# The normalisation behind an attention's output projection, done group by group in the same stage with gamma and beta on Pool

## The chip, the core and the metric

The kernel runs on one core of one Trainium2 chip. Five engines work from their own instruction queues and meet only at semaphores: TensorE (PE; PEld is its weight load), VectorE (DVE), ScalarE (ACT), GpSimd (POOL) and SyncE (SP), which here only starts DMA transfers. The metric is the device time of one execution in microseconds; before the change the median of three runs is 6043.5 us (6042.69 to 6044.06).

## The reference, cut to what matters

The whole model is a graph attention network of two layers, a mixture of experts, a second graph network and a second mixture of experts over 6250 rows of 256 numbers. The change touches the end of each of the two attention layers:

```python
def _ga_layer(h, src, dst, Wq, Wk, Wv, Wo, g, b):
    ...
    agg = jax.ops.segment_sum(msg, dst, num_segments=n).reshape(n, H * DV)
    out = agg @ Wo
    return _layer_norm(out + h, g, b)     # (x - mu) * rsqrt(var + eps) * g + b, along the 256
for l in range(2):
    h = _ga_layer(h, src, dst, Wq[l], Wk[l], Wv[l], Wo[l], ln_g[l], ln_b[l])
```

`agg` is the sum of messages divided by the sum of the weights, head by head; `out` is one product with a 256x256 matrix; then each row is normalised, multiplied by gamma (`ln_g`) and shifted by beta (`ln_b`).

## The kernel before, in words

Rows lie in 50 tiles of 128 rows (`NT`), taken two at a time: 25 groups (`GROUPS2`). The program is a row of stages. Each stage is a block in which every engine has its own list of instructions; at its end the semaphores are cleared and all engines meet (line 149, `all_engine_barrier`), so no instruction of the next stage starts before the last one of this stage is done. Within a stage the order on each engine is the order in which the code is written; nothing reorders it.

`attention_out` is the projection. For group g: DVE multiplies the sums by the reciprocals of the weights (`norm`, line 1570, both inputs in SBUF, 128x512), PE transposes the four 128x128 blocks (`flip`, line 511), ACT copies them out of PSUM (line 1526), PE multiplies by Wo (eight matmuls, line 1550), DVE adds the product in PSUM to the old rows `h` in `rows_a` (line 1583; SP has loaded them, line 1501), and DVE takes the row statistics of the two tiles (`row_stats`, line 404). In body g DVE does norm(g+2), add(g), statistics(g); PE does flip(g+1), then the product of g. DVE, PE, ACT and SP run these bodies in hardware loops of two bodies (`groups`, `groups_ahead`), the last few written out. Pool has nothing to do in this stage.

`layer_norm` is the next stage. SP loads gamma and beta, each to all 128 partitions (lines 455 and 456). DVE works out mean and variance of all 50 tiles in seven small instructions (lines 418 to 429, 128x50), ACT takes the square root (line 487, with the load of its function table), DVE the reciprocal and the bias (lines 432 and 433). Then ACT normalises tile by tile (line 492, 50 instructions) and DVE multiplies by gamma and adds beta, five tiles at a time (lines 478 and 479, 128x1280, ten of each). Small dependent instructions go through `Chain`: each is waited for by its own engine before the next one starts.

Of the kernel before, what the change touches and what calls it, by code (L numbers as in the profile page):

```python
# [62 lines left out]
def bc(ap, shape):  # L63

    return ap.broadcast_to(shape)
# [1411 lines left out]
    return ap.rearrange("(a n) -> a n", a=1).broadcast_to([P, ap.shape[0]])  # L1477


def attention_out(c, wo, name, x=None):  # L1480
# [5 lines left out]
    inv = c.scores[:, 2560:2560 + NT * H]  # L1486
    with Semaphores(nc) as s:
# [5 lines left out]
        zeroed, x_loaded, taken = sem("zeroed"), sem("x_loaded"), sem("stats")  # L1493
        with nc.Block() as block:
            @block.sync
            def _(sp):
                sp.dma_start(w, wo.rearrange("(k p) n -> p k n", p=P)).then_inc(loaded, 16)

                def reload(g, parity):
                    to = c.rows_a[:, bass.ds(g * 2 * D, 2 * D)].rearrange("p (t d) -> p t d", t=2)  # L1500
                    sp.dma_start(to, c.h_dram[bass.ds(g * 2 * P, 2 * P), :].rearrange("(t p) d -> p t d", p=P)
                                 ).then_inc(h_loaded[parity], 16)

                def body(g, parity, ahead):
# [15 lines left out]
            def _(a):  # L1520
                a.sem_inc(copied, 2)

                def body(g, parity, last):
# [31 lines left out]
            def _(v):  # L1555
# [7 lines left out]
                do = Chain(v, step)  # L1563
                do(v.tensor_scalar(inv3, z, 1e-9, None, ALU.add))
                do(v.reciprocal(inv, inv))

# [10 lines left out]
                def body(g, parity, ahead):  # L1577
# [953 lines left out]
def build(nc, x, src, dst, L0_gnn_Wq, L0_gnn_Wk, L0_gnn_Wv, L0_gnn_Wo, L0_gnn_ln_g, L0_gnn_ln_b, L0_gnn_w1, L0_gnn_b1,  # L2531
# [3 lines left out]
    with ExitStack() as ctx:  # L2535
# [3 lines left out]
        with ExitStack() as memory:  # L2539
# [73 lines left out]
```

## Time and profile before

| | |
|---|---|
| median of 3 runs | 6043.5 us |
| profiled execution, its own time | 6044.03 us |
| its span, first to last instruction | 6042.2 us |
| PE / DVE / ACT / POOL busy, share of the span | 74% / 65% / 34% / 47% |
| mean granted TensorE clock | 0.877 of full speed |
| projection of layer 0, layer 1 | 1530.60 to 1601.78, 2988.20 to 3062.02 us |
| normalisation of layer 0, layer 1, to the first transfer of the next stage | 1601.78 to 1640.03, 3062.02 to 3100.70 us |

The shares are means over stages with different limits; in the two stretches that matter here PE is either the busiest engine or idle altogether. In rows of the timeline the first column is the start in us from the beginning of the span, the second the time in us, then engine, line, operation, output<-inputs, shape and how many instructions were merged into the row; in brackets stands how long the engine was idle before it and what ended that.

### The profile page before, as it was taken

Reading aid. Unit: us, or ns where it says so; the run is one execution under the profiler, and the core shown is the slowest. Engines: PE = TensorE matmul, PEld = TensorE weight load, DVE = VectorE, ACT = ScalarE, POOL = GpSimd, SP = SyncE. Lnnn points to the kernel's source line nnn. Section 1 sums busy time; section 2 is a strip of 40 time slices with the busy share of each in tenths; the row PEclk is TensorE's granted clock in tenths of the full one; section 3 lists DMA queues with packets and bytes.
Section 4 is the critical chain, followed back from the end, with each engine's and each line's share of the span. In section 5 each row is a group of like instructions: output and inputs, shape, how many; then the busy total and the mean of one; then the engine's idle time right before and its main releaser. Section 6 shows DMA issues by size and latency. Waiting matters only on the chain. (4 is left out here: it accounts for less than half of the span.)

```text
span 6042.2 us, 94692 instructions
## 1 busy us (share of the span) xinstructions
PE 4482.7 (74%) x23232; PEld 3406.8 (56%) x23437; DVE 3914.2 (65%) x7196; ACT 2030.0 (34%) x4756; POOL 2834.4 (47%) x2751
## 2 busy tenths in 40 slices
PE   0779999999589999999859769364555555356996
PEld 0656666666476666666649769353334333334553
DVE  6678888888668888888666656795444444742332
ACT  0145555555315555555433323320000000223332
POOL 0077777775027777777300010006777777153332
PEclk6899999999799999999979889697777777558998
DMA  6466666665346666666420030012333333133333
GB/s 93 160 197 200 190 192 189 191 192 154 95 145 201 196 191 189 192 190 191 126 67 0 0 109 0 6 37 88 104 104 104 104 104 104 46 123 85 54 54 82
DMA packets 357897, 732.26 MB, mean 121 GB/s; under 512 B 73235, under 2 KB 205225, under 8 KB 357377
## 3 DMA queue, kind: packets, MB, share of 16 engines
q0 software_dynamic: 194912, 575.52, 33.9%
q1 hardware_dynamic: 156372, 143.87, 8.6%
q10 hardware_dynamic: 6350, 9.60, 0.5%
q8 instruction: 137, 2.24, 0.1%
q14 instruction: 126, 1.03, 0.1%
HBM read 627.96 MB, written 107.19 MB: 122 GB/s over the span
## 5 line engine op out<-in xcount | busy, mean ns | idle before, releaser
L1009 POOL DMA_INDIRECT rows_a<-kv_scratch,att_idx x848 | 862.5, 1017 | 887.7 <-ACT att_idx L1046 642.7
L752 POOL DMA_INDIRECT rows_a<-k_scratch,sage_sum_idx x832 | 795.7, 956 | 855.9 <-issue 851.1
L1009 POOL DMA_INDIRECT rows_c<-kv_scratch,att_idx x816 | 877.9, 1076 | 268.5 <-issue 242.2
L1467 PE MATMUL ps<-rows_a 128*128 128x258 f32 x1664 | 607.0, 529 | 470.3 <-DMA rows_a<-k_scratch,sage_sum_idx 305.8
L1147 PE MATMUL ps<-attention_rows_b,att_work 128*128 x3328 | 847.8, 395 | 52.5 <-DVE att_work L1255 36.5
L1066 ACT ACTIVATE attention_rows_b<-ps x1664 | 649.3, 390 | 589.0 <-PE ps L1161 409.7
L1467 PEld LDWEIGHTS ps<-rows_a 128*128 128x128 f32 x1664 | 417.3, 262 | 659.7 <-DVE sage_rows_b L1445 413.0
L1445 DVE TENSOR_TENSOR sage_rows_b<-sage_rows_b,ps 128x258 f32 x832 | 353.1, 424 | 560.9 <-PE ps L1467 365.8
L1147 PEld LDWEIGHTS ps<-attention_rows_b,att_work 128*128 128x128 f32 x3328 | 596.4, 191 | 166.7 <-issue 92.1
L1161 PE MATMUL ps<-rows_a,att_work 128*128 128x264 f32 x1696 | 515.3, 430 | 62.9 <-issue 51.8
L1161 PE MATMUL ps<-rows_c,att_work 128*128 128x264 f32 x1632 | 504.6, 429 | 36.3 <-issue 29.8
L1260 DVE TENSOR_REDUCE att_work<-att_work 128x32 f32<-128x1024 f32 x416 | 508.2, 1222 | 14.3
L1052 ACT ACTIVATE att_work<-ps,att_one_col 128x512 f32<-128x512 f32 x416 | 284.9, 685 | 308.1 <-remote 278.5
L736 ACT ACTIVATE sage_sum_idx<-src_idx 128x8 uint32 (+1 forms) x106 | 22.0, 208 | 1050.2 <-PE ps L1467 1035.6
L1161 PEld LDWEIGHTS ps<-rows_a,att_work 128*128 128x128 f32 x1696 | 257.3, 191 | 173.9 <-issue 107.9
L2524 POOL DMA_INDIRECT token_sums<-rows_a,exp_token x106 | 164.1, 1548 | 390.4 <-DVE rows_a L2495 325.9
L1164 PE MATMUL ps<-att_zeros 128*128 128x1 bf16 x1664 | 279.9, 168 | 54.5 <-ACT attention_rows_b L1066 45.1
L1651 ACT ACTIVATE ffn_raw<-ps,ffn_b 128x256 f32<-128x256 f32 x400 | 190.0, 475 | 370.8 <-PE ps L592 370.8
L1161 PEld LDWEIGHTS ps<-rows_c,att_work 128*128 128x128 f32 x1632 | 244.9, 189 | 116.6 <-issue 67.5
L1164 PEld LDWEIGHTS ps<-att_zeros 128*128 128x128 bf16 x1664 | 161.7, 97 | 241.3 <-issue 202.0
L1255 DVE TENSOR_TENSOR att_work<-ps,rows_a 128x1024 f32<-128x1024 f32 x212 | 257.7, 1215 | 58.6 <-PE ps L1147 40.2
L1058 ACT ACTIVATE att_work<-ps,att_one_col 128x512 f32<-128x512 f32 x416 | 282.5, 679 | 9.4 <-PE ps L1138 9.2
(402 smaller groups left out, 9335.6 us busy)
## 6 DMA issues: line engine op xcount, KB each, us to landing
kv_scratch<-rows_c SPq DMA_DIRECT2D x100, 256.0 KB
slot_in<-rows_c SPq DMA_DIRECT2D x1, 13674.0 KB
rows_a<-slot_in SPq DMA_DIRECT2D x106, 129.0 KB, 2.1
rows_a<-kv_scratch,att_idx POOLq DMA_INDIRECT x848
rows_a<-k_scratch,sage_sum_idx POOLq DMA_INDIRECT x832, 2.8
rows_c<-kv_scratch,att_idx POOLq DMA_INDIRECT x816
h_scratch<-rows_a SPq DMA_DIRECT2D x2, 6400.0 KB
rows_a<-h_scratch SPq DMA_DIRECT2D x50, 256.0 KB
```

The lines of the kernel that those rows point to most:

```text
L752: pool.indirect_dma_start(ring[:, slot, 0:D], None, table, bass.IndirectOffsetOnAxis(ap=idx[:, slot:slot + 1], axis=0)).then_inc(landed[sl ...
L1009: pool.indirect_dma_start(r.halves[h][:, u, 0:KV], None, c.kv_dram[:, :], bass.IndirectOffsetOnAxis(ap=idx[:, slot:slot + 1], axis=0)).the ...
L1052: a.activation(r.st[n % 2].rearrange("p i n -> p (i n)"), c.ps[:, ST_PS:ST_PS + 512], ACT.Relu, bias=c.one_col[:, 0:1], scale=-1.0).then_i ...
L1058: a.activation(r.s[n % 2].rearrange("p i n -> p (i n)"), c.ps[:, S_PS:S_PS + 512], ACT.Relu, bias=c.one_col[:, 0:1], scale=-1.0).then_inc( ...
L1066: a.activation(c.rows_b[:, bass.ds(at[u], QW)], c.ps[:, bass.ds(in_bank(c, at[BATCH + u]), QW)], ACT.Copy).then_inc(copied, 1)
L1147: mm = pe.matmul(c.ps[:, u * D:(u + 1) * D], r.st[n % 2][:, u, :], c.rows_b[:, QW:][:, bass.ds(at[u], D)], start=True, stop=True)
L1161: pe.matmul(c.ps[:, bass.ds(in_bank(c, at[u]), QW)], r.s[n % 2][:, u, :], rows[:, u, D:SLOT], start=False, stop=True, skip_group_check=Tru ...
L1164: pe.matmul(c.ps[:, bass.ds(in_bank(c, at[BATCH + u]), 1)], c.zeros[:, :], c.zeros[:, 0:1], start=True, stop=True)
L1255: v.tensor_tensor(r.prod.rearrange("p (i n) -> p i n", i=BATCH), c.ps[:, 0:BATCH * D].rearrange("p (i n) -> p i n", i=BATCH), r.batch(n)[: ...
L1260: v.tensor_reduce(r.score[n // 4 % ROUND].rearrange("p (h i) -> p i h", h=H)[:, j:j + BATCH, :], r.prod.rearrange("p (i h k) -> p i h k", ...
L1445: v.tensor_tensor(to, to, ps, ALU.add).then_inc(added, 1)
L1467: mm = pe.matmul(c.ps[:, to:to + nw], s_buf[:, q, u, :], rhs, start=True, stop=True)
```

## The change

The stage `layer_norm` behind each projection goes. Its work is put into the block of the projection by a class `NormTail`. Statistics are turned into scale and bias in chunks of four groups (eight tiles): the seven small DVE instructions follow the statistics of groups 3, 7, 11, 15, 19, 23 and, for the last group alone, 24. Two bodies after each chunk ACT takes the square root and DVE reciprocal and bias. ACT normalises group g-7 in body g, behind its copy of g; when the bodies are over it does the two last roots and then the last seven groups. Pool multiplies by gamma and adds beta, one group (128x512) at a time, as soon as ACT has normalised its two tiles. Each Pool instruction waits for the one before it. SP loads gamma and beta ahead of Wo and of the rows. The bodies of ACT and DVE are now written out 25 times (`each_group`); those of PE and SP stay in loops.

```diff
+def each_group(eng, body):
+    for g in range(GROUPS2):
+        body(g, g % 2, min(2, GROUPS2 - 1 - g))
+
+class NormTail:
+    CHUNK = 4
+    ROOT_LAG, APPLY_LAG = 2, 7
...
+    def load(self, sp, gamma, beta):
+        sp.dma_start(self.gb, row_bc(gamma)).then_inc(self.loaded, 16)
+        sp.dma_start(self.bb, row_bc(beta)).then_inc(self.loaded, 16)
...
+    def variances(self, v, do, k):
+        c, (a, b) = self.c, self.cols(k)
+        v.wait_ge(self.taken, b)
...
+        do(v.tensor_tensor(mean, st[:, 1, :], st[:, 4, :], ALU.add))
+        do(v.tensor_scalar(mean, mean, 0.5, None, ALU.mult))
+        do(v.tensor_tensor(tmp, st[:, 1, :], st[:, 4, :], ALU.subtract))
+        do(v.tensor_tensor(tmp, tmp, tmp, ALU.mult))
+        do(v.tensor_tensor(rstd, st[:, 2, :], st[:, 5, :], ALU.add))
+        do(v.scalar_tensor_tensor(rstd, tmp, D / 4.0, rstd, ALU.mult, ALU.add))
+        do(v.tensor_scalar(rstd, rstd, 1.0 / D, LN_EPS, ALU.mult, ALU.add))
+        v.sem_inc(self.var_ready, 1)
+    def scales(self, v, do, k):
...
+        v.wait_ge(self.rooted, k + 1)
+        do(v.reciprocal(c.rstd[:, a:b], c.rstd[:, a:b]))
+        do(v.scalar_tensor_tensor(c.nbias[:, a:b], c.mean[:, a:b], -1.0, c.rstd[:, a:b], ALU.mult, ALU.mult))
+        v.sem_inc(self.scaled, 1)
+    def root(self, a, k):
...
+        a.wait_ge(self.var_ready, k + 1)
+        a.activation(self.c.rstd[:, lo:hi], self.c.rstd[:, lo:hi], ACT.Sqrt).then_inc(self.rooted, 1)
+    def apply(self, a, g):
+        a.wait_ge(self.scaled, g // self.CHUNK + 1)
+        for t in (2 * g, 2 * g + 1):
+            rows = self.c.rows_a[:, t * D:(t + 1) * D]
+            a.activation(rows, rows, ACT.Identity, bias=self.c.nbias[:, t:t + 1],
+                         scale=self.c.rstd[:, t:t + 1]).then_inc(self.normed, 1)
...
+    def gain_and_shift(self, pool):
+        pool.wait_ge(self.loaded, 32)
+        do = Chain(pool, self.made)
+        for g in range(GROUPS2):
+            shape = [P, 2, D]
+            rows = rows3(self.c.rows_a)[:, 2 * g:2 * g + 2, :]
+            pool.wait_ge(self.normed, 2 * g + 2)
+            do(pool.tensor_tensor(rows, rows, bc(self.gb.unsqueeze(1), shape), ALU.mult))
+            do(pool.tensor_tensor(rows, rows, bc(self.bb.unsqueeze(1), shape), ALU.add))
...
             @block.sync
             def _(sp):
+                tail.load(sp, gamma, beta)
                 sp.dma_start(w, wo.rearrange("(k p) n -> p k n", p=P)).then_inc(loaded, 16)
...
                     a.activation(rows_t[:, parity], c.ps[:, parity * 512:parity * 512 + 512], ACT.Copy).then_inc(copied, 1)
-                groups(a, body)
+                    tail.scalar_after(a, g)
+                each_group(a, body)
...
                         row_stats(v, c, c.rows_a, g * 2 + u, taken)
-                groups_ahead(v, body)
-                v.wait_ge(taken, NT)
+                    tail.vector_after(v, tail_do, g)
+                each_group(v, body)
...
-                    attention_out(c, L0_gnn_Wo[l], f"out{l}", x if l == layers - 1 else None)
-                    layer_norm(c, c.rows_a, c.rows_a, f"ln_l{l}", True, L0_gnn_ln_g[l], L0_gnn_ln_b[l])
+                    attention_out(c, L0_gnn_Wo[l], f"out{l}", L0_gnn_ln_g[l], L0_gnn_ln_b[l], x if l == layers - 1 else None)
```

How the instructions stand on DVE shows in its queue. This is the loop of the projection before (`ISA` and `REGISTER_ALU` rows are address work of the loop; 1570 is norm, 1583 the add, 404 the statistics):

```order
-L1569 REGISTER_ALU
-L1570 ISA x2
-L1570 TENSOR_TENSOR layer_scores<-attention_rows_b,layer_scores 128x512
-L1583 ISA
-L1583 TENSOR_TENSOR rows_a<-rows_a,ps 128x512
-L404 ISA
-L404 BN_STATS stats<-rows_a 128x6
-L404 ISA
-L404 REGISTER_ALU
-L404 BN_STATS stats<-rows_a 128x6
```

Behind the statistics comes the norm of a later group, with address work between. After the change this stands on DVE at the end of body 3 and the beginning of body 4 (1675 is now norm, 1688 the add, 1510 to 1516 are the seven instructions of the chunk):

```order
+L404 BN_STATS stats<-rows_a 128x6 x2
+L1510 TENSOR_TENSOR mean<-stats 128x8
+L1511 TENSOR_SCALAR mean<-mean 128x8
+L1512 TENSOR_TENSOR small<-stats 128x8
+L1513 TENSOR_TENSOR small<-small 128x8
+L1514 TENSOR_TENSOR rstd<-stats 128x8
+L1515 SCALAR_TENSOR_TENSOR rstd<-small,rstd 128x8
+L1516 TENSOR_SCALAR rstd<-rstd 128x8
+L1675 TENSOR_TENSOR layer_scores<-attention_rows_b,layer_scores 128x512
+L1688 TENSOR_TENSOR rows_a<-rows_a,ps 128x512
```

The address work is gone, and the seven instructions stand between the statistics of group 3 and norm(6), on which PE's next flip but one depends. On ACT this is the end of the stage after the change (1630 is the copy, 1529 the root, 1535 the normalisation of a tile):

```order
+L1630 ACTIVATE layer_scores<-ps 128x512
+L1535 ACTIVATE rows_a<-rows_a,nbias,rstd 128x256 x2
+L1529 ACTIVATE rstd<-rstd 128x8
+L1529 ACTIVATE rstd<-rstd 128x2
+L1535 ACTIVATE rows_a<-rows_a,nbias,rstd 128x256 x14
+L1593 UNCONDITIONAL_BRANCH
```

Fourteen tiles, the last seven groups, stand behind the root of the last chunk, which needs the statistics of the last group.

## Rows read from the trace of the kernel before

**Rows 1.** Busy time by stretch: us, then each engine, PEclk, DMA share, GB/s

```profile
1530.60:1601.78 71.18, 60.15 (x300) 48.80 (x300) 54.16 (x102) 14.93 (x25) 0.00 (x0) 0.95 0.33 96
1601.78:1640.03 38.25, 0.00 (x0) 0.00 (x0) 32.06 (x29) 26.22 (x52) 0.00 (x0) 0.55 0.02 7
2988.20:3062.02 73.82, 59.67 (x300) 48.47 (x300) 54.46 (x103) 14.91 (x25) 0.00 (x0) 0.95 0.57 179
3062.02:3100.70 38.68, 0.00 (x0) 0.00 (x0) 32.06 (x30) 26.22 (x52) 0.00 (x0) 0.51 0.03 7
```

**Rows 2.** Timeline of layer 0's normalisation stage, all engines

```profile
1602.72 0.36 SPq L455 DMA_DIRECT2D layer_scores<-in_L_gnn_ln_g_dram  x1
...
1602.76 0.25 DVE L418 TENSOR_TENSOR mean<-stats 128x50 f32<-128x50 f32 x1 [0.98 <-PEq L149]
...
1603.13 0.43 SPq L456 DMA_DIRECT2D layer_scores<-in_L_gnn_ln_b_dram  x1
...
1604.32 0.19 DVE L429 TENSOR_SCALAR rstd<-rstd 128x50 f32<-128x50 f32 x1
1604.60 0.24 ACT L487 ACTIVATE rstd<-rstd 128x50 f32<-128x50 f32 x1 [0.60 <-DVEq L430]
1604.88 0.47 DVE L432 RECIPROCAL rstd<-rstd 128x50 f32<-128x50 f32 x1 [0.37 <-ACT rstd L487]
...
1605.97 24.69 ACT L492 ACTIVATE rows_a<-rows_a,nbias,rstd  x50 [1.12 <-DVEq L434]
...
1637.64 1.49 DVE L479 TENSOR_TENSOR rows_a<-rows_a,layer_scores 128x1280 f32<-128x1280 f32 x1
1640.03 0.38 SPq L635 DMA_DIRECT2D rows_c<-in_L_gnn_Wq_dram  x1
```

**Rows 3.** Timeline of DVE in the projection's loop, layer 0: add to add

```profile
1555.46 0.68 DVE L1583 TENSOR_TENSOR rows_a<-rows_a,ps 128x512 f32 x1
...
1560.54 0.68 DVE L1583 TENSOR_TENSOR rows_a<-rows_a,ps 128x512 f32 x1
```

**Rows 4.** Timeline of PE over the same two bodies

```profile
1555.60 0.66 PE L511 MATMUL ps<-ident,layer_scores 128*128 128x128 f32 x4 [0.54 <-DVE layer_scores L1570]
1556.09 1.89 PE L1550 MATMUL ps<-layer_scores 128*128 128x256 f32 x8
1557.82 0.60 PE L511 MATMUL ps<-ident,layer_scores 128*128 128x128 f32 x4
```

**Rows 5.** Timeline of DVE behind the loop, where the bodies are written out

```profile
1594.68 0.75 DVE L404 BATCH_NORM_STATS2 stats<-rows_a  x2
1595.35 0.67 DVE L1570 TENSOR_TENSOR layer_scores<-attention_rows_b,layer_scores 128x512 f32<-128x512 f32 x1
1595.95 0.68 DVE L1583 TENSOR_TENSOR rows_a<-rows_a,ps 128x512 f32<-128x512 f32 x1
1596.66 0.75 DVE L404 BATCH_NORM_STATS2 stats<-rows_a 128x6 f32<-128x256 f32 x2
```

**Rows 6.** Timeline of DVE: a narrow instruction, and a wide reciprocal

```profile
1531.13 2.65 DVE L1565 RECIPROCAL layer_scores<-layer_scores 128x400 f32<-128x400 f32 x1
...
2516.61 0.16 DVE L1314 TENSOR_TENSOR att_work<-att_work 128x1 f32<-128x1 f32 x1
```

**Rows 7.** Timeline of ACT: the copy of group 7, layer 0

```profile
1553.45 0.60 ACT L1526 ACTIVATE layer_scores<-ps 128x512 f32<-128x512 f32 x1 [1.57 <-PE ps L511]
```

**Rows 8.** Pool's instructions by shape: xcount, busy us, mean ns, idle before

```profile
L173 POOL IOTA iota_n<- 128x128 f32 x1 | 0.2, 233 | 0.4 <-PEq L170 0.4
...
L175 POOL IOTA iota_p<- 128x1 f32 x1 | 0.1, 121 | 0.0
```

**Rows 9.** Timeline of POOL in the attention of layer 1

```profile
2500.93 0.95 POOL L1009 DMA_INDIRECT rows_c<-kv_scratch,att_idx  x1 [0.30 <-issue]
2502.18 1.85 POOL L1009 DMA_INDIRECT rows_c<-kv_scratch,att_idx  x1 [0.30 <-issue]
```

**Rows 10.** Timeline of DVE over the same time

```profile
2500.86 1.22 DVE L1260 TENSOR_REDUCE att_work<-att_work 128x32 f32<-128x1024 f32 x1
2501.99 2.35 DVE L1269 TENSOR_TENSOR rows_a<-rows_a 128x1024 f32<-128x1024 f32 x2
```

**Rows 11.** Line 1269 over the whole span: duration ns min/median/max

```profile
L1269 DVE TENSOR_TENSOR rows_a<-rows_a x212: 1212/1217/1221, 355.3 to 2975.2; 128x1024 f32<-128x1024 f32 x106
```

More of the change, by code:

```diff
@@ L1477, in row_bc, with __init__, cols, vector_after @@
     return ap.rearrange("(a n) -> a n", a=1).broadcast_to([P, ap.shape[0]])
-def attention_out(c, wo, name, x=None):
+def each_group(eng, body):
[4 more added lines that the diff above has]
+    ROOT_LAG, APPLY_LAG = 2, 7
+    def __init__(self, c, s, name, taken, gb, bb, add_to=None):
+        self.c, self.taken, self.gb, self.bb, self.add_to = c, taken, gb, bb, add_to
+        self.chunks = -(-GROUPS2 // self.CHUNK)
+        self.loaded, self.step, self.var_ready, self.rooted, self.scaled, self.normed, self.made, self.affine = (
+            s.sem(f"{name}_{n}") for n in ("gain", "tail_step", "var", "root", "scaled", "normed", "made", "affine"))
+    def load(self, sp, gamma, beta):
+        sp.dma_start(self.gb, row_bc(gamma)).then_inc(self.loaded, 16)
+        sp.dma_start(self.bb, row_bc(beta)).then_inc(self.loaded, 16)
+    def cols(self, k):
+        return k * self.CHUNK * 2, min((k + 1) * self.CHUNK * 2, NT)
+    def variances(self, v, do, k):
+        c, (a, b) = self.c, self.cols(k)
+        v.wait_ge(self.taken, b)
+        st = c.stats[:, a * 6:b * 6].rearrange("p (t k) -> p k t", k=6)
+        mean, rstd, tmp = c.mean[:, a:b], c.rstd[:, a:b], c.small[:, a:b]
+        do(v.tensor_tensor(mean, st[:, 1, :], st[:, 4, :], ALU.add))
[7 more added lines that the diff above has]
+    def scales(self, v, do, k):
+        c, (a, b) = self.c, self.cols(k)
+        v.wait_ge(self.rooted, k + 1)
[3 more added lines that the diff above has]
+    def root(self, a, k):
+        lo, hi = self.cols(k)
+        a.wait_ge(self.var_ready, k + 1)
[6 more added lines that the diff above has]
+                         scale=self.c.rstd[:, t:t + 1]).then_inc(self.normed, 1)
+    def vector_after(self, v, do, g):
+        if g % self.CHUNK == self.CHUNK - 1 or g == GROUPS2 - 1:
+            self.variances(v, do, g // self.CHUNK)
+        k = (g - self.CHUNK + 1 - self.ROOT_LAG) // self.CHUNK
+        if (g - self.CHUNK + 1 - self.ROOT_LAG) % self.CHUNK == 0 and k >= 0:
+            self.scales(v, do, k)
+        if g == GROUPS2 - 1:
+            for k in range(self.chunks):
+                if k * self.CHUNK + self.CHUNK - 1 + self.ROOT_LAG > g:
+                    self.scales(v, do, k)
+    def scalar_after(self, a, g):
+        k = (g - self.CHUNK + 1 - self.ROOT_LAG) // self.CHUNK
+        if (g - self.CHUNK + 1 - self.ROOT_LAG) % self.CHUNK == 0 and k >= 0:
+            self.root(a, k)
+        if g >= self.APPLY_LAG:
+            self.apply(a, g - self.APPLY_LAG)
+        if g == GROUPS2 - 1:
+            for k in range(self.chunks):
+                if k * self.CHUNK + self.CHUNK - 1 + self.ROOT_LAG > g:
+                    self.root(a, k)
+            for late in range(g - self.APPLY_LAG + 1, GROUPS2):
+                self.apply(a, late)
+    def gain_and_shift(self, pool):
[7 more added lines that the diff above has]
+            do(pool.tensor_tensor(rows, rows, bc(self.bb.unsqueeze(1), shape), ALU.add))
+            if self.add_to is not None:
+                to = rows3(self.add_to)[:, 2 * g:2 * g + 2, :]
+                do(pool.tensor_tensor(to, to, rows, ALU.add))
+            pool.sem_inc(self.affine, 1)
@@ L1486, in attention_out @@
     inv = c.scores[:, 2560:2560 + NT * H]
+    gb, bb = (c.scores[:, 2560 + NT * H + k * D:2560 + NT * H + (k + 1) * D] for k in range(2))
     with Semaphores(nc) as s:
@@ L1493, in attention_out, with _ @@
         zeroed, x_loaded, taken = sem("zeroed"), sem("x_loaded"), sem("stats")
+        tail = NormTail(c, s, name, taken, gb, bb)
         with nc.Block() as block:
+            @block.gpsimd
+            def _(pool):
+                tail.gain_and_shift(pool)
             @block.sync
             def _(sp):
+                tail.load(sp, gamma, beta)
                 sp.dma_start(w, wo.rearrange("(k p) n -> p k n", p=P)).then_inc(loaded, 16)
@@ L1521, in _, with body @@
                 a.sem_inc(copied, 2)
-                def body(g, parity, last):
+                def body(g, parity, ahead):
                     a.wait_ge(turned, g + 3)
@@ L1562, in _ @@
                 inv3 = inv.rearrange("p (t h) -> p t h", h=H)
-                do = Chain(v, step)
+                do, tail_do = Chain(v, step), Chain(v, tail.step)
                 do(v.tensor_scalar(inv3, z, 1e-9, None, ALU.add))
@@ L2554, in build @@
                     say(c, f"sum{l}")
-                    c.scores_room(layer_memory, f"layer{l}", 2560 + NT * H)
-                    attention_out(c, L0_gnn_Wo[l], f"out{l}", x if l == layers - 1 else None)
-                    layer_norm(c, c.rows_a, c.rows_a, f"ln_l{l}", True, L0_gnn_ln_g[l], L0_gnn_ln_b[l])
+                    c.scores_room(layer_memory, f"layer{l}", 2560 + NT * H + 2 * D)
+                    attention_out(c, L0_gnn_Wo[l], f"out{l}", L0_gnn_ln_g[l], L0_gnn_ln_b[l], x if l == layers - 1 else None)
                     say(c, f"layer{l}")
```

1 line of the change is left out of this document (added).

## The prediction

> **What bounds the kernel now.** I read the busy time by stretch first, then the timeline of the projection and of the normalisation behind it, then the Pool rows; the chain of waits that ended last was of no use, since its pieces lie in the last stage. In a projection PE is busy 60.15 of 71.18 us and DVE 54.16; in the normalisation behind it PE does nothing for 38.25 us (38.68 in layer 1), DVE is busy 32.06 and ACT 26.22, Pool nothing in either [rows 1]. So here two stages stand one behind the other in which different engines work: the first is held by PE and DVE together, the second by DVE alone, whose last instruction ends at 1637.64 + 1.49 = 1639.13 [rows 2]. The barrier behind it costs 0.90 us (to 1640.03). All times below are layer 0's; layer 1 is counted as the same again. The change can win no more than about 37 us in each layer, and it must pay for what it puts into the projection.
>
> **What goes.** From the end of the last statistics, 1601.78, to 1639.13: 37.35 us a layer [rows 1, 2]. One barrier of the two stays and is counted below as 0.9.
>
> **What the loop pays.** Before, a body takes (1560.54 - 1555.46) / 2 = 2.54 us, 10.16 for four [rows 3]. DVE's bodies are now written out; where they were so already, statistics to norm took 0.67 us, norm to add 0.60, add to statistics 0.71: 1.98 a body [rows 5]. PE needs 1557.82 - 1555.60 = 2.22 from flip to flip where it doesn't wait [rows 4]. So without the added work PE would set a pace of about 2.25, better than now. Added on DVE for four groups: seven narrow instructions. At 50 columns they take from 1602.76 to 1604.51, 1.75 us [rows 2]; at one column 0.16 each, 1.12 in all [rows 6]; I take 1.45. Reciprocal and bias: the reciprocal costs (2.65 - 0.47) / 350 = 6 ns a column [rows 2, 6], so about 0.2 at eight, with the bias 0.44 in all. DVE's sum for four bodies, 4 x 1.98 + 1.89 = 9.8, would fit into 10.16. But the seven come in one piece ahead of a norm for which PE's next flip but one waits, and PE has only one body of work in hand. So I hide little of it: 4 x 2.25 + 1.45 + 0.5 = 11.0 for four bodies, 0.84 more than now. Bounds: 9.8 (all hidden), 12.05 (pace as now, nothing hidden). Six chunks: +5.0 (-2.2 to +11.3). SP's two loads ahead of Wo take 0.36 + 0.43 us to issue [rows 2]; PE's first flip needs Wo, so I add 0.5 (0 to 1). The last statistics end at 1601.78 + 5.5 = 1607.3. ACT's added work is no term: two tiles at 24.69 / 50 = 0.49 us [rows 2] and a copy of 0.60 [rows 7] make 1.6 of a body of 2.75. Its table load moves into body 5, where it has the rest of that body.
>
> **What stands behind the last statistics.** The last chunk's seven instructions (1.3), the root (0.24 and its wait, 0.3), then the first two of the last fourteen tiles (1.0): Pool gets group 18 at 1607.3 + 2.6 = 1609.9. Seven groups are left to it, fourteen instructions.
>
> **Pool's price.** The trace has no arithmetic on Pool. Its IOTA costs 0.12 us and 0.88 ns a column ((233 - 121) / 127) [rows 8]. At 512 columns that is 0.57 if the two inputs and the output stream together, 1.02 if the inputs take turns, 1.47 if all three do. Between instructions Pool was idle 0.30 us at each gather [rows 9]; DVE's chained small ones leave 0.03. From start to start that is 0.60 to 1.77. I take 1.02 + 0.30 = 1.32, the middle one with Pool's own gap: 2.64 a group, 18.5 for seven. GPSIMD Engine Reference in the Trainium skill (section 3.1) gives 4497 ns for an add of 2048 columns; a quarter of it is 1.12, an estimate from that page, and the sum by it would end about 5 us later in each layer.
>
> **Pool's whole chain.** ACT's copy of group 7 was at 1553.45 [rows 7]; by the terms above it is now near 1554.8, and Pool begins 1.6 later, at 1556.4. Twenty-five groups at 2.64 are 66: 1622.4 if nothing disturbs it. Something will. In layer 1's attention a gather on Pool takes 0.95 us beside a reduction on DVE, and 1.85 when DVE runs two multiplications with both inputs in SBUF over the whole of it [rows 9, 10]; the multiplications themselves never take over 1.221 [rows 11]. So Pool pays about half of the time under such instructions. In each body there are 0.69 us of norm and on average one and a half narrow ones, 0.95 together; half is 0.47. Over the 17 bodies that Pool shares with DVE: 8.0, and its last instruction ends at 1630.4. That is later than the way over the last statistics, 1609.9 + 18.5 = 1628.4, so Pool's chain sets the end. With the barrier 1631.3 against 1640.03: -8.7 a layer, -17.4 for two. Against the profiled execution's 6044.03 that is 6026.6; it stands 0.5 over the median, so 6026 to 6027. I say 6027. Its own range comes from Pool's pitch: at 1.1 the way over the statistics ends it at 1625.3 (6016); at 1.5 Pool's chain ends at 1639.4, no gain (6044).
>
> **Rivals.**
> *DVE is shut out too.* If a Pool instruction that has begun keeps the second input of every DVE instruction waiting to its end, the cost lands in the loop. Five of the seven narrow instructions, the bias and every norm have two inputs in SBUF. In a chunk Pool has two or three instructions ready when the seven begin (ACT gives it no more, since the next root waits for them): about 2.5 us. Four norms wait some 0.4 each, half an instruction now and then: 1.6. Together 4.1 more for four bodies, and PE can't flip meanwhile. Over 17 bodies 17.4: last statistics 1624.7, then 2.6 + 18.5, barrier: 1646.7, +6.7 a layer, 6057. It decides against the change from 3.8 us a chunk (16 us a layer, all that the tail leaves). Against it: no multiplication on line 1269 was ever longer beside a gather [rows 11]. For it: a gather reads little, arithmetic on Pool reads all the time. SBUF — State Buffer in the Trainium skill (section Who interferes with whom) states just this: a DVE instruction with two SBUF inputs and a Pool instruction that reads SBUF exclude each other, and the second to issue waits for the whole of the first. The trace agrees with that page for Pool's side alone (0.95 to 1.85). Since only Pool is seen to pay in the rows, I keep the chance of this rival below the forecast's.
> *Pool is simply slow.* At 1.77 from start to start its chain is 1556.4 + 88.5 + 8.0, with the barrier 1653.8: +13.8 a layer, 6071. It turns into a loss from about 1.5. For it: three streams and a wait in each instruction; against it: IOTA at 0.88 ns a column leaves room.
> *Nothing collides and the bursts hide.* Loop as now, 1602.3, then 2.6 + 18.5 and the barrier: 1624.3, -15.7 a layer, 6012.
> That the change doesn't take the work out of the second stage can't be: the stage is gone. But seven groups of 25 stay behind the last statistics in any case.
>
> **How the numbers follow.** Forecast 0.42, DVE shut out 0.28, Pool slow 0.14, nothing collides 0.16. A change below 0.2%, 12 us, counts as none. Of the forecast's 0.42 some 0.30 lie over 12 us faster, 0.10 within, 0.02 slower; of the shut-out case, which reaches from 6040 to 6075, 0.16 slower, 0.11 within, 0.01 faster; of the slow Pool 0.10 slower, 0.04 within; of the last 0.15 faster, 0.01 within. Together faster 0.46, same 0.26, slower 0.28. The range takes in the case without collisions almost to its end and the shut-out case past its middle: 6008 to 6061. The likeliest case alone would be 6016 to 6044.
>
> **What would show it.** Pool's rows on 1569 and 1570: start to start 1.32, longer while norm runs. DVE's rows for norm at 0.69: if they show 1 to 2 us, or the narrow ones 1 us, DVE is shut out. Four bodies on DVE at 11.0; at 15 that rival is right. The last statistics near 1607 and Pool's last instruction near 1630. PE's clock in the loop (0.95 over the stage now, with its start) should stay; if PE waits 4 us in a chunk it may fall, and the shut-out case gets worse. The forecast is wrong if Pool ends more than 4 us away from 1630 or if the loop's end moves by over 10.

## The result, and the profile after

The changed kernel took 6063.6 us (median of 8 runs, 6060.1 to 6067.2) against 6043.8 for the kernel before, run beside it: ratio 1.0032, 95% interval 1.0021 to 1.0043. In a later set of runs it was 1.0023 [1.0013, 1.0033], 6069.6 against 6057.8. So the change makes the kernel slower, where I had forecast it faster; 6063.6 also lies over the range. The kernel before took 6043.0 to 6059.2 us, as the median of each of the four sets of runs, so all comparisons below go by the ratio to the kernel before of the same set, or by stages.

By stretch, in the columns of [rows 1]: the projection of layer 0 to its last statistics, what is left behind them up to the next stage's first transfer, and the projection of layer 1.

```profile
1529.10:1623.19 94.09, 64.63 (x300) 51.46 (x300) 76.10 (x154) 35.64 (x68) 48.48 (x36) 0.91 0.26 76
1623.19:1646.14 22.95, 0.00 (x0) 0.00 (x0) 1.85 (x12) 7.08 (x15) 17.68 (x14) 0.53 0.00 0
2993.60:3087.48 93.88, 64.69 (x300) 51.55 (x300) 76.09 (x155) 35.63 (x68) 48.48 (x36) 0.91 0.47 144
```

What stood behind the last statistics is 15.3 us shorter (22.95 against 38.25), but the projection grew from 71.1 to 94.1 us: +23.0. (I count from DVE's first instruction, which in the kernel before came at 1530.7.) Layer 0's stage is 117.0 instead of 109.3 us, +7.7. Layer 1's, from DVE's line 1669 (before: 1564) to the next stage's first transfer, is 117.2 instead of 111.8, +5.4, since its projection before was 2 us longer (73.1). Together 13.1 us, a ratio of 1.0022. (The expectations of the last two runs have +5.0 and 12.7, because they end layer 1's stage at a later transfer.) What the first set shows over that is treated with the last experiment.

The rows of DVE by line answer to [rows 5, 11] (duration in ns, smallest, median and largest; 1675 is norm, 1688 the add, 1510 and 1512 the first and third narrow instruction, 1523 the bias):

```profile
L1675 DVE TENSOR_TENSOR layer_scores<-attention_rows_b,layer_scores x50: 674/692/1728, 1532.2 to 3078.4; 128x512 f32<-128x512 f32 x50
L1688 DVE TENSOR_TENSOR rows_a<-rows_a,ps x50: 674/686/690, 1539.7 to 3086.0; 128x512 f32<-128x512 f32 x50
L1510 DVE TENSOR_TENSOR mean<-stats x14: 161/785/1095, 1548.0 to 3087.5; 128x8 f32<-128x8 f32 x12, 128x2 f32<-128x2 f32 x2
L1512 DVE TENSOR_TENSOR small<-stats x14: 161/1111/1115, 1548.4 to 3087.9; 128x8 f32<-128x8 f32 x12, 128x2 f32<-128x2 f32 x2
L1523 DVE SCALAR_TENSOR_TENSOR nbias<-mean,rstd x14: 160/688/789, 1554.4 to 3089.8; 128x8 f32<-128x8 f32 x12, 128x2 f32<-128x2 f32 x2
```

The add, which reads one input from PSUM, is never over 0.690 us. The instructions with both inputs in SBUF are: norm up to 1.73 instead of 0.69, and an instruction of eight columns takes 1.11 instead of 0.17. Pool's instructions answer to [rows 8, 9], grouped by line (count | busy us, mean ns | idle before them and what ended it):

```profile
L1570 POOL TENSOR_TENSOR rows_a<-rows_a,layer_scores 128x512 f32<-128x512 f32 x50 | 68.0, 1360 | 3.9
L1569 POOL TENSOR_TENSOR rows_a<-rows_a,layer_scores 128x512 f32<-128x512 f32 x50 | 64.3, 1286 | 197.6 <-ACT rows_a L1535 191.9 <-POOL rows_a L1570 5.7
```

Undisturbed one takes 1.265 us, so 100 of them would be 126.5; they took 132.3. Pool lost 5.8 us in two layers, 2.9 in each. DVE lost far more. This is the third chunk of layer 0, the second that meets Pool, on the timeline of Pool, DVE and PE:

```profile
1574.01 1.27 POOL L1569 TENSOR_TENSOR rows_a<-rows_a,layer_scores 128x512 f32<-128x512 f32 x1 [0.18 <-POOL rows_a L1570]
1574.51 0.79 DVE L1510 TENSOR_TENSOR mean<-stats 128x8 f32<-128x8 f32 x1
1575.33 0.17 DVE L1511 TENSOR_SCALAR mean<-mean 128x8 f32<-128x8 f32 x1
1575.35 1.27 POOL L1570 TENSOR_TENSOR rows_a<-rows_a,layer_scores 128x512 f32<-128x512 f32 x1
1575.54 1.11 DVE L1512 TENSOR_TENSOR small<-stats 128x8 f32<-128x8 f32 x1
1576.69 0.17 DVE L1513 TENSOR_TENSOR small<-small 128x8 f32<-128x8 f32 x1
...
1577.62 0.69 DVE L1675 TENSOR_TENSOR layer_scores<-attention_rows_b,layer_scores 128x512 f32<-128x512 f32 x1
...
1578.36 0.66 PE L511 MATMUL ps<-ident,layer_scores 128*128 128x128 f32 x4 [3.22 <-DVE layer_scores L1675]
```

Two pairs of ends show what happens. Pool's first instruction ends at 1574.01 + 1.27 = 1575.28, DVE's L1510, begun 0.77 us before, at 1575.30; Pool's second ends at 1576.62, DVE's L1512 at 1576.65. Each of these two DVE instructions ends when Pool's does, whenever it began. Then Pool is out of work, the rest run at 0.17, and PE has waited 3.22 us for the norm behind them. A norm, eight us later:

```profile
1583.31 1.26 POOL L1570 TENSOR_TENSOR rows_a<-rows_a,layer_scores 128x512 f32<-128x512 f32 x1
1583.40 1.73 DVE L1675 TENSOR_TENSOR layer_scores<-attention_rows_b,layer_scores 128x512 f32<-128x512 f32 x1
1584.75 1.50 POOL L1569 TENSOR_TENSOR rows_a<-rows_a,layer_scores 128x512 f32<-128x512 f32 x1 [0.18 <-POOL rows_a L1570]
```

The norm begins 0.09 us behind Pool's addition and ends 0.56 behind its end (1585.13 against 1584.57): it waits, and then does most of its own work. The next instruction on Pool begins while this norm is still at work and takes 1.50 instead of 1.27. So the wait goes both ways.

The chunks of layer 0 answer to [rows 3]; one chunk is four bodies:

```profile
1589.57 1.09 DVE L1510 TENSOR_TENSOR mean<-stats 128x8 f32<-128x8 f32 x1
...
1603.90 0.79 DVE L1510 TENSOR_TENSOR mean<-stats 128x8 f32<-128x8 f32 x1
...
1618.87 0.47 DVE L1510 TENSOR_TENSOR mean<-stats 128x8 f32<-128x8 f32 x1
```

With 1574.51 they are 15.06, 14.33 and 14.97 us apart, 3.7 us a body, where the loop before took 2.54. And PE is slower behind some chunks, against [rows 4]. First its rows behind the chunk at 1589.57, then the columns of [rows 1] for two pieces of that time (PE's granted clock is the third number from the end):

```profile
1592.78 0.66 PE L511 MATMUL ps<-ident,layer_scores 128*128 128x128 f32 x4 [2.19 <-DVE layer_scores L1675]
1593.27 3.26 PE L1655 MATMUL ps<-layer_scores 128*128 128x256 f32 x8
1597.12 1.89 PE L1655 MATMUL ps<-layer_scores 128*128 128x256 f32 x8
```

```profile
1589.57:1593.20 3.63, 1.44 (x9) 0.98 (x8) 3.28 (x9) 1.19 (x3) 1.06 (x1) 1.00 0.00 0
1593.20:1596.60 3.40, 3.40 (x13) 2.65 (x11) 1.83 (x4) 1.57 (x3) 3.10 (x3) 0.56 0.00 0
```

PE had waited 2.19 us; then the clock is 0.56, close to the lower of its two levels (1.2 of 2.4 GHz), and the product of one group takes 3.26 us instead of 1.89. Behind the chunk at 1574.51, where PE had waited 3.22 us, the clock stayed at 1.00 (1578.40 to 1581.80); behind those at 1559.46 and 1603.90, where it had waited 3.23, it was 0.57 in as long a piece (from 1563.40 and from 1607.75). The length of one wait alone doesn't tell it.

Last, the end of the stage, against [rows 2]:

```profile
1622.44 0.75 DVE L404 BATCH_NORM_STATS2 stats<-rows_a 128x6 f32<-128x256 f32 x2
...
1625.94 1.26 POOL L1569 TENSOR_TENSOR rows_a<-rows_a,layer_scores 128x512 f32<-128x512 f32 x1 [5.27 <-ACT rows_a L1535]
...
1643.97 1.26 POOL L1570 TENSOR_TENSOR rows_a<-rows_a,layer_scores 128x512 f32<-128x512 f32 x1
1646.14 0.39 SPq L635 DMA_DIRECT2D rows_c<-in_L_gnn_Wq_dram  x1
```

From the last statistics (1623.19) 2.75 us to Pool's group 18, 19.3 for seven groups on Pool, 0.9 to the next stage.

### The profile page after: what moved, and what is told of

Its sections match the earlier page's. It is cut to its first block and busy times, and to the rows that moved or that the text cites. A ratio compares the mean times of both kernels' runs of the same rounds, so it can differ in the third digit from the quotient of the medians.

```text
span 6061.7 us, 94382 instructions
## 1 busy us (share of the span) xinstructions
PE 4531.7 (75%) x23436; PEld 3425.5 (57%) x23437; DVE 3897.8 (64%) x7264; ACT 2031.6 (34%) x4768; POOL 2974.9 (49%) x2851
## 5 line engine op out<-in xcount | busy, mean ns | idle before, releaser
L1467 PE MATMUL ps<-rows_a 128*128 128x258 f32 x1664 | 626.4, 542 | 456.8 <-DMA rows_a<-k_scratch,sage_sum_idx 335.5
L1260 DVE TENSOR_REDUCE att_work<-att_work 128x32 f32<-128x1024 f32 x416 | 508.2, 1222 | 14.3
L2629 POOL DMA_INDIRECT token_sums<-rows_a,exp_token x106 | 165.8, 1564 | 390.4 <-DVE rows_a L2600 326.1
```

The costliest lines, as they stand in the source:

```text
L1260: v.tensor_reduce(r.score[n // 4 % ROUND].rearrange("p (h i) -> p i h", h=H)[:, j:j + BATCH, :], r.prod.rearrange("p (i h k) -> p i h k", ...
L1467: mm = pe.matmul(c.ps[:, to:to + nw], s_buf[:, q, u, :], rhs, start=True, stop=True)
```

## Experiments

**Theories.** X: a DVE instruction with two SBUF inputs and a Pool instruction that reads SBUF shut each other out, and that is what lengthens the loop. W: it is the added narrow instructions and the written-out bodies themselves that lengthen it. A third came up on the way: the burst of narrow instructions in one piece stops PE, and PE is slow behind it. All figures of a stage are those of layer 0 unless layer 1 is named, counted from DVE's first instruction there; "last statistics" is the end of the last statistics instruction. The kernel before has them at 71.1 and the stage's end at 109.3; the changed kernel at 94.1 and 117.0.

### Pool left out

```diff
-            do(pool.tensor_tensor(rows, rows, bc(self.gb.unsqueeze(1), shape), ALU.mult))
-            do(pool.tensor_tensor(rows, rows, bc(self.bb.unsqueeze(1), shape), ALU.add))
```

> Pool's two instructions for each group are left out (gamma and beta are not applied); all else is as after the change. Theory X (a Pool instruction that has begun keeps DVE instructions with two SBUF inputs waiting): with Pool silent every norm takes 0.69 us and every narrow instruction 0.17, four bodies take about 11 us instead of 15, the last statistics of layer 0 come near 1606 instead of 1623 and the stage ends behind ACT's last tile, near 1615: about 62 us less in all, near 6001. Theory W (the written-out bodies and the seven narrow instructions cost the loop by themselves): four bodies stay at 15 and only Pool's rest behind ACT goes, about 13 us a layer: near 6037.

Measured: ratio 0.9923 [0.9906, 0.9939], last statistics 79.1, stage 88.6, four bodies 11.45 us apart. Its projection, and a piece behind a chunk's burst, in the columns of [rows 1]:

```profile
1537.80:1616.92 79.12, 59.18 (x300) 48.24 (x300) 62.63 (x154) 35.65 (x68) 0.00 (x0) 0.96 0.31 90
...
1582.40:1585.80 3.40, 3.40 (x20) 2.99 (x19) 2.80 (x7) 2.17 (x4) 0.00 (x0) 1.00 0.00 0
```

So W is worth 79.1 - 71.1 = 8.0 us, and Pool's presence 94.1 - 79.1 = 15.0. DVE is busy 62.63 instead of 76.10 us: 13.5 us of the changed kernel's DVE time is waiting that looks like work. PE is busy 59.18 instead of 64.63, at a mean clock of 0.96 instead of 0.91; I put the 5.45 us between them down to its slow products. Behind this burst PE waited 1.74 us and the clock stayed at 1.00.

### The kernel before, with bodies written out

```diff
-                groups_ahead(v, body)
+                each_group(v, body)
```

(and the same on ACT.)

> The kernel before, with nothing changed but that the bodies of DVE and ACT in the projection are written out 25 times. Theory X and the prediction's term for the loop: without address work PE sets the pace, about 2.25 us a body instead of 2.54, 7 us a layer: near 6030. Theory W: written-out code is what costs; no gain or a loss, 6044 or more.

Measured: ratio 0.9981 [0.9971, 0.9991]; last statistics 65.9, stage 104.2.

```profile
1537.60:1603.48 65.88, 60.42 (x300) 48.05 (x300) 54.03 (x102) 14.93 (x25) 0.00 (x0) 0.95 0.35 104
```

Writing the bodies out gains 5.2 us by itself (in layer 1 the stage is 7.2 shorter). So the fair base for the added work is 65.9: the narrow instructions, reciprocals, biases, ACT's added work and the two loads ahead of Wo (the first statistics come 0.9 us later) cost 13.2 us without Pool, and Pool 15.0 more.

### Norm's second input in PSUM

```diff
-    inv = c.scores[:, 2560:2560 + NT * H]
+    inv = c.ps[:, 4 * 512:4 * 512 + NT * H]
```

> After the change, but the reciprocals that norm multiplies by lie in PSUM, so norm has one SBUF input; the narrow instructions keep two. Theory X: norm stays at 0.69 us beside Pool; the narrow ones still wait up to 1.1; four bodies near 13 us instead of 15: 16 to 20 us less, near 6046. Theory W: no change, 6064.

Measured: 1.0012 [1.0002, 1.0022]; last statistics 89.8, stage 112.8. Norm and the third narrow instruction:

```profile
L1675 DVE TENSOR_TENSOR layer_scores<-attention_rows_b,ps x50: 669/678/689, 1542.4 to 3082.0; 128x512 f32<-128x512 f32 x50
...
L1512 DVE TENSOR_TENSOR small<-stats x14: 161/1113/1117, 1558.4 to 3091.5; 128x8 f32<-128x8 f32 x12, 128x2 f32<-128x2 f32 x2
```

Norm now never exceeds 0.689, with Pool as busy as ever; the narrow ones, left in SBUF, wait as before. For norm it is the second input in SBUF that decides. That gave back 4.3 of the 15 us; the stage is 4.2 shorter, where I had expected 8 to 10 a layer.

### All of them with one input in SBUF, and the same without Pool

```diff
+        half = c.ps[:, 5 * 512:5 * 512 + 3 * (b - a)].rearrange("p (k t) -> p k t", k=3)
+        mean_ps, tmp_ps = (c.ps[:, 6 * 512 + n * NT + a:6 * 512 + n * NT + b] for n in range(2))
+        do(v.tensor_copy(half, st[:, 3:6, :]))
-        do(v.tensor_tensor(mean, st[:, 1, :], st[:, 4, :], ALU.add))
+        do(v.tensor_tensor(mean, st[:, 1, :], half[:, 1, :], ALU.add))
...
-        do(v.tensor_tensor(tmp, tmp, tmp, ALU.mult))
+        do(v.tensor_copy(tmp, tmp_ps))
+        do(v.tensor_tensor(tmp_ps, tmp, tmp_ps, ALU.mult))
```

This makes nine narrow instructions of seven.

> As the one before, and the narrow instructions too have at most one SBUF input (the other one in PSUM, nine instructions instead of seven). Theory X: no DVE instruction waits for Pool any more, four bodies near 11.4 us, the last statistics near 1607, Pool's seven last groups behind them: the stage ends near 1630 instead of 1646, in all 32 us less, near 6031. Theory W: 6064 or a little more, for two more instructions in each chunk.

Measured: 1.0007 [0.9998, 1.0017]; last statistics 88.5, stage 111.8. Expected were some 78 (near 1607, where the changed kernel has 1623); by the 79.1 of the run without Pool, X alone asks for some 81 (two more instructions of 0.17 in each of six chunks).

```profile
1536.10:1624.55 88.45, 65.83 (x300) 53.33 (x300) 64.95 (x166) 35.66 (x68) 45.74 (x36) 0.88 0.27 81
```

```profile
L1513 DVE TENSOR_TENSOR mean<-stats,ps x14: 156/167/169, 1555.1 to 3085.1; 128x8 f32<-128x8 f32 x12, 128x2 f32<-128x2 f32 x2
...
L1679 DVE TENSOR_TENSOR layer_scores<-attention_rows_b,ps x50: 668/678/689, 1539.4 to 3076.6; 128x512 f32<-128x512 f32 x50
```

DVE no longer waits for Pool (busy 64.95 instead of 76.10; only the last narrow instruction, a `tensor_scalar` from SBUF to SBUF, still takes up to 0.24), and yet little is won: PE is busy 65.83 us at a clock of 0.88. To see whether Pool or the longer burst does that, I took Pool's two instructions out of this version (gamma and beta are then not applied):

> As the version with reciprocals and partial results in PSUM, but Pool's two instructions of every group are left out (gamma and beta are not applied). Times from DVE's first instruction of layer 0's projection. That version's last statistics ended at 88.5 us, four bodies took 13.55 and PE's product took 3.1 to 3.5 us once a chunk, with every DVE instruction at its own length. Theory A, the burst of nine narrow instructions is by itself long enough to stop PE, and PE is slow behind it: the same without Pool, four bodies 13 to 13.5, last statistics 86 to 88, granted clock near 0.88. Theory B, it takes Pool at work for PE to slow down: four bodies 11.45 + 2 x 0.17 = 11.8, last statistics near 81, product never over 2.1, clock 0.95. With A ratio to before near 0.995, with B near 0.993.

Measured: 0.9953 [0.9936, 0.997]; last statistics 88.6, as with Pool, chunks 13.6 apart. The projection, the piece behind the burst at 1575.14, and PE's rows there:

```profile
1530.70:1619.34 88.64, 65.97 (x300) 53.26 (x300) 64.90 (x166) 35.64 (x68) 0.00 (x0) 0.88 0.25 80
...
1578.40:1581.80 3.40, 3.40 (x11) 2.71 (x10) 1.34 (x3) 1.57 (x3) 0.00 (x0) 0.54 0.00 0
```

```profile
1577.86 0.92 PE L511 MATMUL ps<-ident,layer_scores 128*128 128x128 f32 x4 [2.17 <-DVE layer_scores L1677]
...
1578.57 3.35 PE L1657 MATMUL ps<-layer_scores 128*128 128x256 f32 x8
```

Theory A of the expectation holds. The burst of nine makes PE wait 2.17 us (1.74 with seven), the product takes 3.26 to 3.53 us behind four of the five bursts inside the loop, at a clock of 0.52 to 0.56, and Pool has no part in it. (Behind the first burst PE waits 1.89 us and the clock stays at 1.00.) The version with operands in PSUM had cured the collision, worth 15.0, and brought a loss of its own of 88.6 - 79.1 = 9.5 us.

### Pool that writes and doesn't read

```diff
-            do(pool.tensor_tensor(rows, rows, bc(self.gb.unsqueeze(1), shape), ALU.mult))
-            do(pool.tensor_tensor(rows, rows, bc(self.bb.unsqueeze(1), shape), ALU.add))
+            for n in range(2):
+                do(pool.iota(self.c.scores[:, 2560 + NT * H + 2 * D:2560 + NT * H + 4 * D], [[1, 2 * D]], base=0,
+                             channel_multiplier=0, allow_small_or_imprecise_dtypes=True))
```

> As the changed kernel, but in place of its multiplication and addition Pool runs two instructions per group that only write 128x512 numbers to a spare place and read nothing (gamma and beta are not applied); order and waits as in the changed kernel. Theory X, what holds DVE up is Pool's reading of SBUF: seven narrow instructions at 0.16 to 0.17 and norm at 0.67 to 0.69 although Pool is at work, four bodies 11.45 and last statistics near 79 us as with Pool idle; Pool at about 0.57 per instruction, 14 of them with 0.3 between them behind the last statistics, stage 93 against 88.6 with Pool idle, ratio near 0.994. Rival, any access of Pool shuts DVE out: narrow ones up to 0.6, norm up to 1.2, four bodies near 13, last statistics near 85, ratio near 0.997.

Measured: 0.9931 [0.9915, 0.9948]; last statistics 79.3, stage 92.2. Its projection, by line norm and Pool's instructions, and a norm that begins beside Pool:

```profile
1533.40:1612.67 79.27, 59.31 (x300) 48.35 (x300) 62.68 (x154) 35.64 (x68) 20.11 (x36) 0.96 0.29 90
```

```profile
L1676 DVE TENSOR_TENSOR layer_scores<-attention_rows_b,layer_scores x50: 673/684/694, 1536.5 to 3045.2; 128x512 f32<-128x512 f32 x50
...
L1570 POOL IOTA layer_scores<- x100: 557/557/563, 1560.2 to 3064.5; 128x512 f32 x100
```

```profile
1560.17 1.19 POOL L1570 IOTA layer_scores<- 128x512 f32 x2 [77.14 <-ACT rows_a L1535]
...
1560.98 0.68 DVE L1676 TENSOR_TENSOR layer_scores<-attention_rows_b,layer_scores 128x512 f32<-128x512 f32 x1
```

Pool is at work for 20 us of the loop and norm has two inputs in SBUF. In the two layers 16 norms begin while Pool writes, and none takes over 0.694. So Pool's being at work, and its writing to SBUF, don't hold a norm. For the narrow instructions this run shows nothing: Pool's short instructions were over before each burst began, and none of the narrow ones began beside one. Nor does it show alone that reading makes the difference, since Pool's instruction here is also of another kind and under half as long (0.557 instead of 1.27). From DVE's side the two runs with operands in PSUM show it: take the second SBUF input away and the wait is gone, with Pool as it was.

### The last seven groups on DVE

DVE does them behind its last scales, two or three groups at a time.

```diff
-        for g in range(GROUPS2):
+        for g in range(self.BY_POOL):
...
+    BY_POOL = 18
...
+    def last_by_vector(self, v, do):
+        v.wait_ge(self.loaded, 32)
+        for lo, hi in ((18, 20), (20, 22), (22, 25)):
+            shape = [P, 2 * (hi - lo), D]
+            rows = rows3(self.c.rows_a)[:, 2 * lo:2 * hi, :]
+            v.wait_ge(self.normed, 2 * hi)
+            do(v.tensor_tensor(rows, rows, bc(self.gb.unsqueeze(1), shape), ALU.mult))
+            do(v.tensor_tensor(rows, rows, bc(self.bb.unsqueeze(1), shape), ALU.add))
```

> The changed kernel, but the last seven groups' gamma and beta are done by DVE behind its last scales, not by Pool. The loop should stay as it is: chunks of 15.0, last statistics 94.1. Behind them 19.3 us of Pool give way to 7.0 of ACT and some 1.2 of DVE, so the stage is 10 to 11 us shorter a layer, 106 instead of 117.0: ratio near 0.9995 against 1.0032. Rival, DVE's last instructions with two inputs in SBUF collide with what Pool has left: not more than half of that gain, ratio 1.0015.

Measured: 0.9986 [0.9977, 0.9996]; last statistics 94.5, stage 107.8. The loop is unchanged, as expected; the stage is 9.2 us shorter, where 10 to 11 were expected, since DVE works on its seven groups from 1629.94 to 1638.53, longer than ACT's 6.97 us. This alone puts the changed kernel ahead of the kernel before, though only just.

### The narrow instructions spread

```diff
-    CHUNK = 4
-    ROOT_LAG, APPLY_LAG = 2, 7
+    CHUNK = 5
+    ROOT_LAG, APPLY_LAG = 4, 10
...
     def vector_after(self, v, do, g):
+        for part in range(3):
+            k = (g - part - self.CHUNK + 1) // self.CHUNK
+            if (g - part + 1) % self.CHUNK == 0 and k >= 0:
+                self.variances(v, do, k, part)
```

Of the nine narrow instructions three stand behind each of three bodies. Operands are in PSUM as above, and the last seven groups are DVE's, whose gamma and beta lie in PSUM too.

> Reciprocals and partial results in PSUM, five chunks of five groups, and the nine narrow instructions spread, three behind each of three bodies; root and scales four bodies behind the chunk, ACT normalises group g-10 in body g; Pool does gamma and beta of groups 0 to 17, DVE those of 18 to 24 from a copy of gamma and beta in PSUM. All of the work is done. If collision and burst together are what the change costs: every DVE instruction at its own length, no stop of PE over 1 us, clock 0.95, a body 2.3 plus (9 x 0.17 + 0.44) / 5 = 0.4, so 2.3 to 2.7, last statistics at 66 to 76; behind them five groups on ACT (5 us), about 2 ahead of them and 1.2 on DVE behind: stage 75 to 86 against 109.3 before and 117.0 with the change; ratio 0.988 to 0.992. If Pool at work slows PE by itself: last statistics near 86, stage 95, ratio near 0.995.

Measured: 0.9928 [0.9911, 0.9944]; last statistics 75.4, stage 89.6. The projection and what is behind it, and one line:

```profile
1530.70:1606.09 75.39, 60.21 (x300) 47.73 (x300) 62.78 (x146) 34.17 (x65) 38.16 (x30) 0.95 0.30 95
1606.09:1620.26 14.17, 0.00 (x0) 0.00 (x0) 11.66 (x20) 8.56 (x18) 7.67 (x7) 0.58 0.00 0
```

```profile
L1527 DVE TENSOR_SCALAR rstd<-rstd x10: 173/913/1226, 1557.6 to 3044.8; 128x10 f32<-128x10 f32 x10
```

The loop came out in the expected range, with the clock at 0.95. The end didn't: 14.2 us instead of some 8. DVE's own seven groups take 9.0 us from 1610.29, and ahead of them the last narrow instruction, one input and its output in SBUF, takes up to 1.23 beside Pool. That kind, too, is held. The Trainium skill's page SBUF — State Buffer (section Who interferes with whom) names `tensor_scalar` among those that can take the ports shared with Pool; the row agrees (0.17 to 1.23).

In a second version that instruction reads PSUM, and Pool does 19 groups.

> The spread version with two changes: the last narrow instruction, which read and wrote SBUF and took up to 1.23 us beside Pool, now reads PSUM, and Pool does 19 groups instead of 18. That instruction should take 0.17 always, which takes 1.0 us out of what stands behind the last statistics, and DVE ends 1.2 us earlier: stage 87 to 88 instead of 89.6 in each layer, ratio 0.9922 to 0.9926 against 0.9928. If a single SBUF input was never the reason, it still takes up to 1.2.

```diff
-            do(v.scalar_tensor_tensor(rstd, tmp_ps, D / 4.0, rstd, ALU.mult, ALU.add))
-            do(v.tensor_scalar(rstd, rstd, 1.0 / D, LN_EPS, ALU.mult, ALU.add))
+            do(v.scalar_tensor_tensor(tmp_ps, tmp_ps, D / 4.0, rstd, ALU.mult, ALU.add))
+            do(v.tensor_scalar(rstd, tmp_ps, 1.0 / D, LN_EPS, ALU.mult, ALU.add))
```

Measured: 0.9926 [0.9913, 0.994], stage 87.8: 1.8 us less.

```profile
1537.60:1611.65 74.05, 60.58 (x300) 48.01 (x300) 61.20 (x146) 34.16 (x65) 36.62 (x29) 0.95 0.33 96
1611.65:1625.40 13.75, 0.00 (x0) 0.00 (x0) 9.62 (x20) 8.56 (x18) 11.70 (x10) 0.53 0.00 1
```

```profile
L1527 DVE TENSOR_SCALAR rstd<-ps x10: 168/168/170, 1564.8 to 3047.0; 128x10 f32<-128x10 f32 x10
```

Read from PSUM it is never over 0.170. Its ratio can't be told from that of the first spread version; both do all of the work and beat both kernels, and the one with written-out bodies alone (0.9981).

### Spread, but with operands in SBUF

The first spread version with reciprocals and partial results back in SBUF, seven narrow instructions in pieces of 2, 2 and 3.

> The spread version (five chunks of five groups, narrow instructions spread over three bodies, Pool 18 groups, DVE the last seven), but reciprocals and partial results back in SBUF: seven narrow instructions in pieces of 2, 2 and 3, and norm with two inputs in SBUF. Last statistics so far: burst in SBUF 94.1, burst in PSUM 88.5, spread in PSUM 75.4. If the collision costs by itself and the stop of PE by itself: norm and the first narrow instruction of a piece held 0.5 to 0.6 each in most bodies, a body near 3.3, last statistics 86 to 91. If the collision is harmful only where it lengthens a burst until PE's clock falls: pieces stay short, clock 0.95, a body 2.7 to 2.8, last statistics 76 to 79.

Measured: 0.9973 [0.9962, 0.9984]; last statistics 85.3, stage 102.1. That is just below the 86 to 91 of the expectation's first reading, and far from the second's 76 to 79.

```profile
1536.30:1621.56 85.26, 62.17 (x300) 49.06 (x300) 72.21 (x138) 34.16 (x65) 41.25 (x31) 0.94 0.28 84
```

```profile
1595.13 1.27 POOL L1591 TENSOR_TENSOR rows_a<-rows_a,layer_scores 128x512 f32<-128x512 f32 x1
1595.22 1.21 DVE L1521 TENSOR_TENSOR rstd<-stats 128x10 f32<-128x10 f32 x1
```

The four last statistics are now: burst in SBUF 94.1, burst in PSUM 88.5, spread in SBUF 85.3, spread in PSUM 75.4. The collision costs 9.9 us even where the mean clock is 0.94; the two cures gain 18.7 us together, 5.6 and 8.8 alone. (The spread versions also have chunks of five, not four.)

### Both kernels once more

> The changed kernel as it is, once more. The stage measures 117.0 and 109.3 us in layer 0 and 5.0 more than before in layer 1, 12.7 in all or a ratio of 1.0021; measured was 1.0032 [1.0021, 1.0043], 7 us more. If those 7 us are chance or the chip: ratio near 1.0021. If the changed kernel costs time outside its two stages too: 1.0030 to 1.0035 again, and the profile shows it behind the second stage.

> The kernel before as it is, for a profile on the same chip: ratio 1.000. Its time from the second projection's stage to the end is to be compared with that of the changed kernel's profile: 2931.6 us before and 2941.4 with the change so far. The same if the difference came from the chip or from chance, some 7 to 10 us less than the changed kernel's if it belongs to the change.

Measured on one chip: changed kernel 1.0023 [1.0013, 1.0033], kernel before 0.9997 [0.9987, 1.0007]. The stages are 117.1 and 109.3 us in layer 0, 117.0 and 111.9 in layer 1: 7.8 and 5.2, 13.0 in all, 1.0021. From the next stage's first transfer to the end it is 2952.0 us with the change and 2951.7 without. In the profiles of the first set that was 2950.9 and 2941.5; so the kernel before alone differs by 10 us there between two sets. The 7 us more of the first set aren't the change's; where they come from remains open.

## Why the prediction was wrong

The failing step is the one in "Pool's whole chain": "So Pool pays about half of the time under such instructions", with 8.0 us for Pool and nothing for DVE. Pool paid 2.9 us a layer, DVE 13.5. With that, "What the loop pays" fell too: 11.0 us for four bodies were 14.3 to 15.1. I had taken it from gathers beside line 1269 [rows 9 to 11], where the gather grew and the multiplication never did. These rows hold no arithmetic on Pool, and the runs show that it matters what Pool does: a norm is held by a multiplication on Pool and not by an instruction that writes as much. Why a gather, which grew, never held line 1269 wasn't tried.

The other steps, one by one:
- What goes, and the barrier: right. Forecast behind the last statistics 2.6 + 18.5 + 0.9 = 22.0; measured 22.95.
- Pool's price: near, by two errors that cancel. 1.32 from start to start forecast, of 1.02 of work and 0.30 between; undisturbed it is 1.27 of work and 0.08 or 0.18 between, 1.34 and 1.44 in turn from start to start (seven groups in 19.3 us). The range's two ends, 0.60 and 1.77, held it.
- The start of Pool's chain: 1556.4 forecast, 1555.90 measured; counted from DVE's first instruction, which came 1.7 us earlier in this execution, 25.7 and 26.8. Its end on its own account: wrong in kind. I had it working without a pause; it was out of work behind every chunk (idle 2.2 to 2.6 us behind each of the four chunks in the middle, 5.3 ahead of the last seven groups), because the next root on ACT stands ahead of ACT's next tiles and waits for DVE's burst.
- The loop without collision: four bodies 11.45, not 11.0; last statistics at 79.1 instead of 76.6 from DVE's first instruction. 2.5 us short a layer, inside the bounds.
- The rival "DVE is shut out too" is what happened: chunk 15.1 (14.3 to 15.1), last statistics at 94.0 from DVE's first instruction (94.1), stage 116.0 (117.0), +6.7 a layer (+7.7 and +5.4). Its 6057 is what the stages give, 6044.0 + 13.1 = 6057.1. I gave it 0.28 and should have made it the forecast. Its break-even was worked out wrongly: 3.8 us a chunk leaves out the 5.5 us that the loop had been charged already. From 1607.3 to 1640.03 - 22.0 there are 10.7 us a layer, 2.5 a chunk, so less of a collision than I wrote was enough for a loss. The Trainium skill's page SBUF — State Buffer (section Who interferes with whom) spoke for it, in both directions; I let rows of another kind of Pool instruction outweigh it.
- That the rival's sum came out so near is partly luck. Its DVE waits were too many (17.4 a layer, 13.5 measured), the loop under them too short (11.0 for 11.45), and the slow PE (5.45 us of busy time) was no part of its 4.1 us a chunk.
- "Pool is simply slow" and "nothing collides and the bursts hide" are out: 1.39 from start to start on Pool, and a collision of 15 us.
- What would show it was right to name: the narrow rows at 1 us, four bodies at 15, and a falling clock.

## What to carry to other kernels

Before work is moved to Pool beside a busy DVE, count the DVE instructions that have two inputs in SBUF, or one input and output there in a `tensor_scalar`: beside arithmetic on Pool with its operands in SBUF each waited here to the end of Pool's instruction, and of the tiny ones, 0.17 us long, one could pay 0.9. One input in PSUM ends the wait (what has to be copied there costs an instruction); but then look at the next thing, here the burst in one piece, behind which PE ran slow, and spread it. Rows of one kind of instruction on an engine (a gather) aren't evidence for another kind (arithmetic): where the trace has none of the kind, a stated rule deserves more than the nearest rows.

## What the runs showed of the hardware

- A DVE instruction of 128x8 with two SBUF inputs took 1.11 us instead of 0.17 beside a Pool instruction of 1.27, ending 0.02 to 0.03 us behind it; a norm (128x512) took up to 1.73 instead of 0.69, and Pool's own up to 1.60 when a norm was under way.
- A reciprocal with its one input and output in SBUF, 128x10, stayed at 0.20 to 0.22 beside Pool, while a `tensor_scalar` of the same shape took up to 1.23.
- Beside Pool writing alone (128x512 in 0.557 us) 16 norms with two SBUF inputs began, and none took over 0.694.
- PE's clock: behind PE's waits of 2.17 to 2.19 us it was 0.52 to 0.56 while the next product ran; behind those of 1.74 and 1.89, and one of 2.09, it stayed at 1.00; behind three of 3.22 to 3.23 it was 0.57 twice and 1.00 once. What decides it remains open.
